# A hybrid block (attention, experts, convolution, experts): moments on another engine, running sums by TensorE, logits by row halves, four product buffers

### Which function is being tuned?

```python
x = x + attention(layernorm(x))
x = x + experts(layernorm(x))            # top 2 of 8 experts, capacity limited
x = x + conv(layernorm(x))               # below; b = 8 replaced by the 2 rows of x, l = 2048
x = x + experts(layernorm(x))

def conv(x):                             # H = 16 heads of d = 8, K = 31 taps
    avg = cumsum(x, axis=1) / arange(1, l + 1)[None, :, None]
    ci = avg.reshape(b, l, H, d).transpose(0, 2, 1, 3).reshape(b * H, l, d)
    pc = ci @ W_pe + b_pe
    dyn, gate = pc[..., :K], pc[..., K:]
    w = softmax(stt + sigmoid(gate) * dyn, axis=-1)
    w = where(t_idx + k_idx - (K - 1) >= 0, w, 0)
    out = 0
    for kk in range(K):
        out += w[:, :, kk:kk + 1] * padded(ci)[:, kk:kk + l, :]
    v = merge_heads(out) @ W_fc.T + x    # residual
    return layernorm(v) * gamma + beta

# in experts, per token, m the larger of the two logits:
ev = exp(top_v - m); top_p = ev / (sum(ev) + 1e-12)
```

### Which lines change?

It does these things:

- The running sum over rows is made by PE: in place of a transpose with the identity, the rows are multiplied with `up_to`, a 128 x 512 matrix with ones on and above the diagonal of its first 128 columns and ones behind; DVE's scan and its table of ones go, and a carry of one column and one fused instruction stay.
- The moments of the residual rows for the convolution's norm ("z") are made by ACT, by a Copy and a Square with gathered sums (`accum_out`), for group g+3 in the turn of g; POOL makes the mean and the root from them. Only group 0 keeps the old way.
- The negated mean of every other norm moves from DVE to POOL, behind the root. (On DVE it is gone from every norm, also where nothing read it.)
- In the second routing, the denominator is made by ACT (Identity with a bias of one), and DVE's reciprocal writes into the rows directly.
- The logits: the weights are laid out so that 64 contraction rows (8 heads) give both gate and dyn of 8 heads in one bank; two products on the row halves 0 to 63 and 64 to 127 fill a pair of banks, then two of the bias. Tanh and the gate wait for all four.
- The products go round four buffers instead of two; the two new ones lie over `xb` and `yb`, which are idle in this stage.

```diff
             def gap_exp(i, q, r):
...
-                eng.activation(e_gap[:, :], gap[:, :], ACT.Exp).then_inc(s["gap_exp"], 1)
+                if r == 0:
+                    eng.activation(e_gap[:, :], gap[:, :], ACT.Exp).then_inc(s["gap_exp"], 1)
+                else:
+                    eng.activation(e_gap[:, :], gap[:, :], ACT.Exp).then_inc(s["e_gap_late"], 1)
+                    eng.wait_ge(s["e_gap_late"], i * GPB + q + 1)
+                    eng.activation(den[:, :], e_gap[:, :], ACT.Identity, bias=one[:, 0:1]).then_inc(s["gap_exp"], 1)
...
+            def z_moments(g):                                     # ACT, at the end of turn g-3
+                eng.wait_ge(x_back[g], 16)
+                for j in range(GT):
+                    ins = eng.activation(unread[:, j, :], tile_of(X, *row(g), j), ACT.Copy, accum_out=z_sum[:, j:j + 1])
+                ins.then_inc(s["z_summed"], 1)
+                eng.wait_ge(s["z_meaned"], g)
+                for j in range(GT):
+                    ins = eng.activation(unread[:, j, :], tile_of(X, *row(g), j), ACT.Square, bias=neg_mean["z"][:, j:j + 1],
+                                         accum_out=z_square[:, j:j + 1])
+                ins.then_inc(s["z_squared"], 1)
...
+            def z_mean(g):                                        # POOL, behind shift_x of turn g-2
+                eng.wait_ge(s["z_summed"], g)
+                eng.tensor_scalar(neg_mean["z"][:, :], z_sum[:, :], -1.0 / C, None, ALU.mult).then_inc(s["z_meaned"], 1)
...
-                eng.tensor_scalar(neg_mean[norm][:, :], mv[norm][:, :, 0], -1.0, None, ALU.mult)   # DVE, in moments
-                eng.tensor_scalar(var_eps[norm][:, :], mv[norm][:, :, 1], scale, eps, ALU.mult, ALU.add)\
-                   .then_inc(s[f"var_{norm}"], 1)
+                if norm == "r":
+                    ins = eng.scalar_tensor_tensor(var_eps[norm][:, :], mv[norm][:, :, 1], 1.0 + LN_EPS, eps[norm][:, :],
+                                                   ALU.mult, ALU.add)
+                else:
+                    ins = eng.tensor_tensor(var_eps[norm][:, :], mv[norm][:, :, 1], eps[norm][:, :], ALU.add)
+                ins.then_inc(s[f"var_{norm}"], 1)
...
+                eng.tensor_scalar(neg_mean[norm][:, :], mv[norm][:, :, 0], -1.0, None, ALU.mult).then_inc(s["rooted"], 1)  # POOL, in scale_shift
...
-                chain(eng.tensor_scalar(den[:, :], e_gap[:, :], 1.0, 1e-12, ALU.add, ALU.add))
-                chain(eng.reciprocal(prob[:, :], den[:, :]))
-                eng.tensor_copy(xf[p][:, :, WEIGHT], prob[:, :])
-                eng.tensor_tensor(xf_twin[p][:, :, WEIGHT], e_gap[:, :], prob[:, :], ALU.mult)
+                if r == 0:
+                    chain(eng.tensor_scalar(den[:, :], e_gap[:, :], 1.0, 1e-12, ALU.add, ALU.add))
+                chain(eng.reciprocal(xf[p][:, :, WEIGHT], den[:, :]))
+                eng.tensor_tensor(xf_twin[p][:, :, WEIGHT], e_gap[:, :], xf[p][:, :, WEIGHT], ALU.mult)
...
-                chain(eng.tensor_tensor_scan(cum[p][:, :], ones_f[:, :], bank[7][:, :],
-                                             0.0 if q == 0 else cum[1 - p][:, GN - 1:GN], ALU.mult, ALU.add))
+                past = 0.0 if q == 0 else carry[1 - p][:, 0:1]
+                if q + 1 < GPB:
+                    chain(eng.tensor_scalar(carry[p][:, :], bank[7][:, GN - 1:GN], past, None, ALU.add))
...
-                eng.tensor_tensor(ci[p][:, :], cum[p][:, :], inv_count[:, GN * q:GN * (q + 1)], ALU.mult)\
-                   .then_inc(s["ci_ready"], 1)
+                eng.scalar_tensor_tensor(ci[p][:, :], bank[7][:, :], past, inv_count[:, GN * q:GN * (q + 1)],
+                                         ALU.add, ALU.mult).then_inc(s["ci_ready"], 1)
...
-                eng.wait_ge(s["prod_added"], eighth(i, q, o) - 2)
-                eng.tensor_tensor(prod[odd][:, :, :], taps[p][:, odd:D:2, g:g + GN],
+                eng.wait_ge(s["prod_added"], eighth(i, q, o) - 4)
+                eng.tensor_tensor(prod[o % 4][:, :, :], taps[p][:, odd:D:2, g:g + GN],
                                   over(eT[p][:, g, :], 1, 4), ALU.mult).then_inc(s["prod_ready"], 1)
...
-                    mm = eng.transpose(bank[7][:, P * j:P * (j + 1)], z[(i * GPB + q) % 3][:, j, :], ident[:, :])
+                    mm = eng.matmul(bank[7][:, P * j:GN], z[(i * GPB + q) % 3][:, j, :], up_to[:, 0:GN - P * j],
+                                    start=(j == 0), stop=(j == GT - 1))
...
-                for at, w, part, name in ((0, gate_w, 1, "gate_ready"), (2, dyn_w, 0, "dyn_ready")):
-                    bk = bank[at + j % 2][:, :]
-                    eng.matmul(bk, ci[q % 2][:, P * j:P * (j + 1)], w[:, :, :].rearrange("p h k -> p (h k)"),
-                               start=True, stop=False)
-                    eng.matmul(bk, ones[:, 0:P], bpe_parts[:, part, :, :].rearrange("p h k -> p (h k)"),
-                               start=False, stop=True).then_inc(s[name], 1)
+                rows = [slice(P // 2 * n, P // 2 * (n + 1)) for n in range(2)]
+                for n in range(2):
+                    eng.matmul(pair[j % 2][:, n, :], ci[q % 2][rows[n], P * j:P * (j + 1)],
+                               logit_w[rows[n], :, :, :].rearrange("p a h k -> p (a h k)"), start=True, stop=False)
+                for n in range(2):
+                    mm = eng.matmul(pair[j % 2][:, n, :], ones[rows[n], 0:P],
+                                    bpe_parts[rows[n], :, :, :].rearrange("p a h k -> p (a h k)"), start=False, stop=True)
+                    mm.then_inc(s["logits_in"], 1)
```

More of the change, by code:

```diff
@@ L81, in hybrid_block @@
         ones = sb("ones", [P, GN], bf16)
-        ones_f = sb("ones_f", [P, GN])
+        up_to = sb("up_to", [P, GN])
         same_head = sb("same_head", [P, H])
@@ L86, in hybrid_block @@
         minus_half = sb("minus_half", [P, GT])
+        one = sb("one", [P, 1])
         iota_e = sb("iota_e", [P, E])
@@ L91, in hybrid_block @@
         wpe_sb = sb("wpe_sb", [P, 2 * K])
[L92 to L96, removed]
+        HH = H // 2
+        half_head = sb("half_head", [P, HH])
+        logit_w = sb("logit_w", [P, 2, HH, KP])
+        bpe_sb = sb("bpe_sb", [P, 2, HH, KP])
+        bpe_hi = sb("bpe_hi", [P, 2, HH, KP], bf16)
+        bpe_parts = sb("bpe_parts", [P, 2, HH, KP], bf16)
+        part_row = sb("part_row", [P, 3])
         stt_sb = sb("stt_sb", [P, H, K])
@@ L107, in hybrid_block @@
         X = sb("X", [P, NT, C])
+        eps = {n: sb(f"eps_{n}", [P, GT]) for n in "arzv"}
         stats, mv, var_eps, rstd, neg_mean, shift = (
@@ L134, in hybrid_block @@
         arena_w = sb("arena_w", [P, 4096])
+        rows_io = sb("rows_io", [P, 2 * CT * (SLOT_W + C)])
         def carve(arena):
@@ L154, in hybrid_block @@
         _, prod_two = carve(arena_w)
+        _, io_two = carve(rows_io)
+        _, prod_more = carve(rows_io)
         zeros = arena_w[:, 0:CT * C].rearrange("p (t c) -> p t c", c=C)
@@ L167, in hybrid_block @@
         attT = att_two("attT", [P, GN])
+        z_sum, z_square = sb("z_sum", [P, GT]), sb("z_square", [P, GT])
+        unread = sb("unread", [P, GT, C])
         xf, xf_twin = two("xf", [P, GT, SLOT_W]), two("xf_twin", [P, GT, SLOT_W])
@@ L188, in hybrid_block @@
         den = sb("den", [P, GT])
-        prob = sb("prob", [P, GT])
         w12_sb = two("w12_sb", [P, 2 * F])
         w3_sb = two("w3_sb", [P, FT, C])
-        xb = two("xb", [P, CT, SLOT_W])
+        xb = io_two("xb", [P, CT, SLOT_W])
         send_at = two("send_at", [P, CT], u32)
-        yb = two("yb", [P, CT, C])
+        yb = io_two("yb", [P, CT, C])
         z = [sb(f"z{n}", [P, GT, C]) for n in range(3)]
-        cum = two("cum", [P, GN])
+        carry = two("carry", [P, 1])
         ci = two("ci", [P, GN])
@@ L206, in hybrid_block @@
         eT = conv_two("eT", [P, 4, GN])
-        prod = prod_two("prod", [P, 4, GN])
+        prod = prod_two("prod", [P, 4, GN]) + prod_more("prod", [P, 4, GN])
         w_inv = conv_sb("w_inv", [P, GT, H])
@@ L212, in hybrid_block @@
         v_hat = conv_sb("v_hat", [P, GT, C])
-        bank = [ctx.enter_context(nc.psum_tensor(f"bank{n}", [P, 512], fp32)) for n in range(8)]
+        pair = [ctx.enter_context(nc.psum_tensor(f"pair{n}", [P, 2, 512], fp32)) for n in range(2)]
+        bank = [t[:, n, :] for t in pair for n in range(2)]
+        bank += [ctx.enter_context(nc.psum_tensor(f"bank{n}", [P, 512], fp32)) for n in range(4, 8)]
         s = {n: sem(n) for n in (
@@ L230, in hybrid_block @@
             "x_kept", "x_convolved", "x_stored", "stored",
-            "var_z", "rstd_z", "z_ready", "zT_ready", "ci_ready",
-            "gate_ready", "dyn_ready", "tanh_ready", "gated_ready", "max_ready",
+            "var_z", "z_summed", "z_meaned", "z_squared", "rstd_z", "z_ready", "zT_ready", "ci_ready",
+            "logits_in", "tanh_ready", "gated_ready", "max_ready",
             "sub_ready", "eT_ready", "exp_ready", "prod_ready", "prod_added", "norm_ready",
```

(80 more changed lines are left out.)

16 lines of the change are left out of this document (8 added, 8 removed).

### Where does the old version spend its time?

One profiled execution on the slowest core, in us unless ns is written; L12 is line 12 of the kernel. 1 busy time (PEld: TensorE's weight loads), 2 busy tenths in 40 slices (PEclk: granted clock), 3 DMA queues, 4 the chain that ended last, 5 costly groups with the idle time before them and its releaser, 6 DMA issues. The chain is left out here.

```text
span 1011.3 us, 15729 instructions
## 1 busy us (share of the span) xinstructions
PE 780.9 (77%) x5256; PEld 618.3 (61%) x5264; DVE 654.9 (65%) x1544; ACT 320.9 (32%) x688; POOL 634.8 (63%) x508
## 2 busy tenths in 40 slices
PE   4767562499999993687887878768681599999993
PEld 3656451499999993332443434334241599999993
DVE  4777776457555542589999999999872245555541
ACT  1322110244444441313423324232221344444440
POOL 5236777168777775214566777677555468777874
PEclk9977555699999997779787977888765699999997
DMA  9993121245444434540422505144103244444434
GB/s 201 222 219 91 58 66 55 69 71 96 88 85 83 84 30 87 114 94 0 105 73 60 117 14 115 37 90 98 40 26 99 64 85 85 85 83 83 85 32 104
DMA packets 106242, 85.87 MB, mean 85 GB/s; under 512 B 12544, under 2 KB 89728, under 8 KB 106112
## 3 DMA queue, kind: packets, MB, share of 16 engines
q1 hardware_dynamic: 79040, 66.02, 27.7%
q0 software_dynamic: 27136, 19.02, 14.0%
HBM read 47.72 MB, written 39.39 MB: 86 GB/s over the span
## 5 line engine op out<-in xcount | busy, mean ns | idle before, releaser
L558 POOL DMA_INDIRECT resid<-yb,send_at x160 | 251.4, 1571 | 91.9 <-DVE yb L1073 48.5
L1393 PE MATMUL bank<-xbT_hi,w_lo 128*128 128x256 f32 x640 | 195.3, 305 | 5.1 <-DVE xbT_lo L1054 4.9
L1395 PE MATMUL bank<-xbT_hi,w_hi 128*128 128x256 f32 x640 | 181.8, 284 | 0.0
L1394 PE MATMUL bank<-xbT_lo,w_hi 128*128 128x256 f32 x640 | 181.7, 284 | 0.0
L1063 DVE TENSOR_TENSOR hid<-silu_g,bank 128x512 f32<-128x512 f32 x160 | 109.9, 687 | 93.4 <-PE bank L1395 66.8
L1195 DVE TENSOR_TENSOR arena_w<-taps,arena 128x2048 f32<-128x2048 f32 x64 | 156.8, 2453 | 10.1 <-PE bank L1535 4.9
L1418 PE MATMUL bank<-w_sb,hid 128*128 128x128 f32 x1280 | 155.6, 275 | 0.0
L729 ACT ACTIVATE silu_g<-bank 128x512 f32<-128x512 f32 x160 | 94.1, 588 | 177.1 <-PE bank L1395 177.0
L1418 PEld LDWEIGHTS bank<-w_sb,hid 128*128 128x128 f32 x1280 | 149.8, 192 | 0.0
L520 POOL DMA_INDIRECT slots<-xf,scatter_at x64 | 102.4, 1600 | 59.5 <-DVE scatter_at L1046 38.2
L1393 PEld LDWEIGHTS bank<-xbT_hi,w_lo 128*128 128x128 f32 x640 | 122.9, 192 | 7.3 <-DVE xbT_lo L1054 5.7
(11 more groups left out here) (172 smaller groups left out, 1237.7 us busy)
## 6 DMA issues: line engine op xcount, KB each, us to landing
taps<-ci_pad SPq DMA_DIRECT2D x56, 257.5 KB, 5.7
slots<-arena_w SPq DMA_DIRECT2D x16, 650.0 KB, 13.0
xb<-slots SPq DMA_DIRECT2D x16, 650.0 KB, 6.7
w_sb<-w12T SPq DMA_DIRECT2D x16, 512.0 KB, 3.9
w_sb<-w3T SPq DMA_DIRECT2D x16, 256.0 KB, 4.3
resid<-X SPq DMA_DIRECT2D x16, 256.0 KB, 2.3
resid<-yb,send_at POOLq DMA_INDIRECT x160, 3.3
taps<-ci_pad SPq DMA_DIRECT2D x8, 257.0 KB, 8.0
```

Of the source, the lines that this page charges most:

```text
L558: eng.indirect_dma_start(resid[r], bass.IndirectOffsetOnAxis(send_at[b][:, t:t + 1], 0), yb[b][:, t, :], None, compute_op=ALU.add).then_in ...
L1393: eng.matmul(to, ws[1], xs[0], start=True, stop=False)
L1394: eng.matmul(to, ws[0], xs[1], start=False, stop=False)
L1395: return eng.matmul(to, ws[0], xs[0], start=False, stop=True)
```

### What were the times without the change?

| what | value |
|---|---|
| median of 3 runs | 1013.99 us (1013.09 to 1014.88) |
| the profiled execution's own time | 1013.07 us |
| its span in the trace | 1011.3 us |
| mean granted TensorE clock, share of full | 0.843 |
| busy over the span: PE, DVE, ACT, POOL | 780.9, 654.9, 320.9, 634.8 us |

### What did the forecast say?

The prediction took DVE as the bound from 460 to 690 us. Its savings summed to about 42 us, cut by a third to about 28 us, giving 986 us, 971 to 1001 us in 8 of 10 cases.

### Did it help?

Change in run time: +2.4%.

The changed kernel took 1038.19 us (median of 4 runs, 1035.95 to 1040.04) against 1013.84 us before in the same comparison: 1.0238 times as long, 95% interval 1.0216 to 1.0261. The forecast was 986 us. The profiled execution has a span of 1036.2 us at a mean granted TensorE clock of 0.822 (before 1011.3 us at 0.843).

What follows compares the result with a forecast made beforehand.

Steps and rivals of the forecast that it cites:

- What leaves DVE there should leave the span nearly whole, until another engine takes over: From 460 to 690 us, DVE, busy 217.02 of 230 us, sets the pace; work removed there shortens the span nearly fully.
- The list of what leaves DVE: Per-group DVE savings: z moments 19 us, scan 9 us, denominator about 8 us, two other negated means 2 us.
- a gain of 9 us (the scan): DVE's scan, 1.27 us, goes and a one-column add returns: 1.1 us per group, 9 us for eight groups.
- longer running-sum product on PE: Work added to PE, counted as lying on an engine with room; no time given.
- can only help PE: Logits by row halves relieve PE, which would else be near its limit at the new pace; no size given.
- 19 us of gain: z moments leaving DVE: 2.8 us per group, for seven groups 19 us.
- what was expected of them: Four buffers remove part of the 10.1 us that stands before DVE's products, say 4 us.
- 14 us of gain: Buffers say 4 us, denominator about 8 us in all, two other negated means 2 us.
- the third that was taken off: Cut from 42 to about 28 us for the shift_v wait, a longer POOL chain, and latency in first and last turns.
- The way to the other side that was named: ACT's z moments, waiting for POOL, delay tanh, gates and DVE: 6 us per turn over eight turns, about 1020 us; slower 0.07.

Runs made afterwards that it cites:

- the order at the end of the turn: Changed kernel with ACT making e_gap and den right behind the last exponentials and TensorE the count ahead of the running sum: 1029.33 us, ratio 1.0152.

### Why was the prediction wrong?

The main cause of the outcome is the running sum on TensorE. With this part alone on the kernel before it took 1.70% more (1032.42 us); with the changed kernel's running sum put back to DVE's scan the loss fell from 2.38% to 0.72% (1020.87 us). For each group the eight products with the triangle of ones took 2.40 us with TensorE at full clock and 4.61 us at half clock, where four transposes had taken 0.63 and 1.09 us; DVE's scan, which they saved, took 1.27 us. That this part costs 17 to 18 us is shown both ways; how the loss comes about is read from waits, in three places. The running sums of the first two groups, where the pipeline has nothing else to do, are waited for directly (4.9 us before, 12.2 after). In the later turns they stand in TensorE's order ahead of the count of the routing, for which DVE must wait before it can start the next group's products (no wait before, 6.4 us in all in the changed kernel, 10.7 us with this part alone). And they delay what TensorE does around them: with this part alone DVE's products waited 20.4 us for TensorE in place of 4.9, and in the changed kernel, where two more buffers take that wait away, DVE stands 28.6 us for den, the denominator of the routing, in place of 17.3 with the scan put back. How den, which ACT makes, comes later by the running sum was not followed step by step, and the third place is no price by itself: with the row halves alone DVE's products waited as long for TensorE (21.9 us) at a loss of 3 us.

Point by point:

- "What leaves DVE there should leave the span nearly whole, until another engine takes over" was the step that failed. DVE was busy 217 of 230 us, and that was read as slack of the others. But DVE closes each turn with two results of others, e_gap (the exponential of the routing, made by ACT) and the count (made by TensorE), and in the five turns (42 to 44 us each) that prepare the running sum of a later group, e_gap was at most 1.2 us ahead of DVE; in two of them DVE already waited 0.6 us for it. DVE did 22 us less after the change, and its idle time grew by 47 us. Idle work put on DVE in every turn where the z moments had stood cost nothing (1036.12 against 1038.19 us). The list of what leaves DVE, 38 us without the buffers, was itself too long against the 22 us: the products alone took 5.7 us more than before.
- The running sum was entered as a gain of 9 us (the scan), and the "longer running-sum product on PE" was counted among what lies on engines with room, with no price. TensorE's 184 of 230 us is an average; at the start of the pipeline and at the end of the turn it is on the path. This term was mis-sized, from a gain of 9 us to a loss of 18 us.
- The logits by row halves "can only help PE": they made TensorE's own part of the logits shorter, and the granted clock lower (0.83 to 0.79 with this part alone), so that the 32 small products behind them took 7.0 us in place of 3.6 to 4.1. Alone this part cost 0.33%. It is not the clock alone that cost the 24 us: with the row-half products made twice the clock rose from 0.76 to 0.82 and the time stayed at 1038.90 us.
- The moments of the z norm, put at 19 us of gain, cost 0.42% alone. Without them DVE's seventh product comes earlier and meets a scatter of POOL, which took 2.85 us in place of 0.98; POOL's fourth subtraction, ACT's last exponentials and e_gap come later, and DVE's wait for e_gap grew from 1.3 to 14.3 us.
- The four product buffers did what was expected of them: the products' wait for TensorE (4.9 us) went. These, the denominator on ACT and the negated means on POOL, together put at 14 us of gain, were not tried alone. The three parts that were tried alone sum to 2.45% where the whole change cost 2.38%, so that, if the parts simply add, the rest comes to nothing within about half a per cent (5 us), and the 14 us did not arrive. That they simply add is not shown: the running sum shows in other waits alone than in the whole.
- A part of the third that was taken off stood for the wait for POOL's shift of the v norm, behind which DVE waits for ACT's normed rows. That wait did grow, from 11.4 to 20.6 us. Whether by the negated mean on POOL, as was said, is not shown: with the running sum alone, and the negated means still on DVE, it was already 17.5 us, and with the scan put back in the changed kernel it was still 18.5 us.
- The way to the other side that was named, a late tanh behind ACT's z moments, did not happen: in one turn that was read they had ended 5.6 us before ACT could start the next tanh. The waits came at den and the count instead.

What stays open: how much of the running sum's 18 us is its own length in the order, and how much is that TensorE's clock was lower with it (0.77 against 0.83 from 460 to 690 us). With this part alone the two turns that made the running sum at full clock lost 0.0 and 2.0 us, the three at half clock 4.2 to 6.6 us. But the clock is not all of it: the changed kernel made the running sums of all five turns at full clock, and three of these turns were still 3.4 to 3.9 us longer than with the scan put back, the other two not; the stretch up to the first division, where its three running sums took 4.61, 4.61 and 4.08 us, was 7.3 us longer. A run that holds the clock was not made.

### What carries over to other kernels?

A busy share of 94% says which engine is fullest, not how far the others are behind it. Before work is moved, read in several turns of the trace when the other inputs of the full engine's next step are ready: where the distance is small (here 1.2 us at most), moving work off the full engine gives little unless the others' chain gets shorter too, and work put on the others ahead of that step can cost more than it saved.

Moving work to an engine with room is priced by its place in that engine's order and by that engine's clock there. Here 1.3 us of scan bought 1.8 us of products beyond the transposes at full clock, and 3.5 us at half clock, ahead of a result that the next step needed, and at the start of the pipeline with nothing to hide them.

Undo each part alone and do each alone. Here the parts' effects nearly added up (2.45 against 2.38%), and this pair of readings found the cause where three other mechanisms that the trace showed (the clock, the collision, the order at the end of the turn) were each real and worth 9 us or less.

### What did the runs show of the hardware?

TensorE's granted clock followed a pause of its own. In one turn of the changed kernel (556 to 604 us) it was 1.00 (2.4 GHz) up to 576 us, TensorE then stood 5.67 us for a gate of DVE, and from 580 to 600 us it was 0.50 (1.2 GHz), though TensorE was busy; the same 32 small products took 3.6 to 4.1 us in seven turns of the kernel before and 7.01 us in seven of the changed one. This is as the Trainium skill has it in TensorE: Matmul & The Clock Gate, section What's actually happening: the throttled state is the default and activity releases it. The trace agrees with the direction; less work for TensorE (logits by halves) gave a slower TensorE right behind it, and making the products twice brought the clock back at no cost in time.

In the turns shown an indirect transfer that POOL issues took 0.98 us where no large product of DVE was under way and 2.85 us where one was. The Trainium skill says in GPSIMD Engine Reference, section Specifications, that the two engines share their SBUF interfaces and contend when DVE reads two inputs from SBUF; these products do, and the trace agrees. Two short instructions of POOL show it too: the negated mean for the routing (128 x 4), which in the turn read starts 0.5 us into such a product, took 1.77 us on average in the first seven turns, and that of the z norm 0.23 us.

A gathered sum on ACT is two entries: over 128 elements the Copy took 0.30 us and the read of its sum 0.19 us behind it; for the Square they were 0.39 and 0.19 us.
